# Eight-core attention kernel: order of the head on ScalarE and VectorE, and output slots, halves and maxima buffers at the end

## The diff under test

In the head, ScalarE sums three batches of group 1 before it casts group 3 and the fourth after it; it casts groups 4 and 5 ahead of the query and key weights, and group 6 ahead of the sums of group 3. VectorE makes the sums of group 8 after the second value piece of group 9; before, they stood ahead of that piece and of the centring of the key of group 1. At the end, the outputs of groups 61, 62 and 63 are written into input slots 1, 2 and 3 in place of the output ring, with waits on the last readers of those slots in place of the wait on an earlier store. The output of group 63 is made, and stored, in two halves of two batches; the second half is accumulated in another PSUM bank (the first of `t_banks`). The maxima get four slots in place of two, so that the scores of group 62 wait for the exponentials of groups up to 58 in place of those up to 60, and VectorE takes the first inverse of group 61 before the maxima of group 62.

```diff
--- before.py
+++ after.py
@@ -88,7 +88,7 @@
         v = sb("v", [N, V_RING, NH, GROUP, DPH])
 
         qk = sb("qk", [128, QK_RING, 2, GROUP, NH + 1, FH])
-        neg_max = sb("neg_max", [N, 2, NH, GROUP])
+        neg_max = sb("neg_max", [N, ROW_RING, NH, GROUP])
         row_sum = sb("row_sum", [N, ROW_RING, NH, GROUP])
         row_inv = sb("row_inv", [N, ROW_RING, NH, GROUP])
         attn = sb("attn", [N, ATTN_RING, NH, GROUP, N])
@@ -212,6 +212,10 @@
                 return o_bank if d % 2 == 1 else qk_bank
             return first_value_bank if d % 2 == 1 and d < GROUPS - 7 else o_bank
 
+        def last_output_bank(pair):
+
+            return (o_bank, t_banks[:, 0:BANK])[pair]
+
         def project_bank(s, which):
 
             if s >= SINGLE:
@@ -219,6 +223,10 @@
             if s < 2 and which == KEY:
                 return t_banks[:, s * BANK:(s + 1) * BANK]
             return o_bank if (s % 2 == 0 or s in (3, 5)) and which == KEY else qk_bank
+
+        def output_to(d):
+
+            return x_in[:, d % X_RING, :, :] if d >= GROUPS - OUT_RING else o_sb[:, d % OUT_RING, :, :]
 
         def shared(c):
 
@@ -266,7 +274,12 @@
 
             def store(e):
                 sp.wait_ge(o_copied, e + 1)
-                sp.dma_start(out[e], o_sb[:, e % OUT_RING, :, :]).then_inc(out_stored[e % OUT_RING], DMA)
+                sp.dma_start(out[e], output_to(e)).then_inc(out_stored[e % OUT_RING], DMA)
+
+            def store_half(e, pair):
+                sp.wait_ge(o_copied, e + pair + 1)
+                batches = slice(2 * pair, 2 * pair + 2)
+                sp.dma_start(out[e][:, batches, :], output_to(e)[:, batches, :]).then_inc(out_stored[e % OUT_RING], DMA)
 
             def cross(s):
                 sp.wait_ge(qk_copied, 2 * s + 2)
@@ -322,10 +335,13 @@
             token_values(GROUPS - 3)
             store(GROUPS - 7)
             token_values(GROUPS - 1)
-            for e in range(GROUPS - 6, GROUPS):
+            for e in range(GROUPS - 6, GROUPS - 1):
                 store(e)
+            store_half(GROUPS - 1, 0)
+            store_half(GROUPS - 1, 1)
             for r in range(OUT_RING):
-                sp.wait_ge(out_stored[r], DMA * ((GROUPS - 1 - r) // OUT_RING + 1))
+                halves = 1 if r == (GROUPS - 1) % OUT_RING else 0
+                sp.wait_ge(out_stored[r], DMA * ((GROUPS - 1 - r) // OUT_RING + 1 + halves))
 
         @block.gpsimd
         def _(pool):
@@ -393,9 +409,9 @@
                 act.wait_ge(x_loaded[a % X_RING], DMA * (a // X_RING + 1))
                 nc.scalar.copy(x_hi[:, a % SPLIT_RING, :, :], x_in[:, a % X_RING, :, :]).then_inc(hi_ready, 1)
 
-            def sums(u):
-
-                for b in range(GROUP):
+            def sums(u, batches=range(GROUP)):
+
+                for b in batches:
                     for g in range(NH):
                         at = u % SPAN * GROUP + b
                         if u < SPAN:
@@ -405,7 +421,8 @@
                         last = nc.scalar.activation(unused,
                                                     x_in[:, u % X_RING, b, g * FH:(g + 1) * FH], ACT.Copy,
                                                     accum_out=xsum[:, u // SPAN % 2, g, at:at + 1])
-                last.then_inc(xsum_share_ready, 1)
+                if b == GROUP - 1:
+                    last.then_inc(xsum_share_ready, 1)
 
             def attn_t_copy(d, pair):
                 act.wait_ge(attn_t_ready, 2 * d + pair + 1)
@@ -417,7 +434,7 @@
                 for b in range(GROUP):
                     last = nc.scalar.activation(
                         attn[:, c % ATTN_RING, g, b, :], score_banks(c)[:, g * BANK + b * N:g * BANK + (b + 1) * N], ACT.Exp,
-                        bias=neg_max[:, c % 2, g, b:b + 1], scale=1.0, accum_out=row_sum[:, c % ROW_RING, g, b:b + 1])
+                        bias=neg_max[:, c % ROW_RING, g, b:b + 1], scale=1.0, accum_out=row_sum[:, c % ROW_RING, g, b:b + 1])
                 last.then_inc(exp_done, 1)
 
             def token_exponentials(s):
@@ -440,16 +457,17 @@
             nc.scalar.copy(x_hi[:, 0, 2:4, :], x_in[:, 0, 2:4, :]).then_inc(hi_ready, 1)
             high_part(1)
             high_part(2)
+            sums(1, range(0, 3))
             high_part(3)
-            sums(1)
+            sums(1, range(3, GROUP))
+            high_part(4)
+            high_part(5)
             act.wait_ge(wqk_loaded, DMA)
             nc.scalar.mul(wqk[:, QUERY, :], wqk[:, QUERY, :], INV_SQRT).then_inc(wq_scaled, 1)
             act.wait_ge(wq_scaled, 1)
             nc.scalar.copy(wqk_hi[:, :, :], wqk[:, :, :]).then_inc(wqk_hi_ready, 1)
-            high_part(4)
-            high_part(5)
+            high_part(6)
             sums(3)
-            high_part(6)
             high_part(7)
             sums(5)
             high_part(8)
@@ -566,7 +584,7 @@
             def maxima(c):
                 dve.wait_ge(s_ready, c + 1)
                 for g in range(NH):
-                    nc.vector.tensor_reduce(neg_max[:, c % 2, g, :],
+                    nc.vector.tensor_reduce(neg_max[:, c % ROW_RING, g, :],
                                             score_banks(c)[:, g * BANK:(g + 1) * BANK].rearrange("p (b n) -> p b n", b=GROUP),
                                             AX.X, ALU.max, negate=True).then_inc(max_ready, 1)
 
@@ -587,11 +605,24 @@
 
                 dve.wait_ge(o_ready, d + 1)
 
-                wait(dve, out_stored[d % OUT_RING], DMA * (d // OUT_RING))
+                if d >= GROUPS - OUT_RING:
+                    dve.wait_ge(lo_ready, GROUPS - 1)
+                    dve.wait_ge(xsum_share_ready, scalar_sums(GROUPS - 1))
+                else:
+                    wait(dve, out_stored[d % OUT_RING], DMA * (d // OUT_RING))
                 nc.vector.tensor_tensor(
-                    o_sb[:, d % OUT_RING, :, :].rearrange("p b (h d) -> p b h d", h=NH),
+                    output_to(d).rearrange("p b (h d) -> p b h d", h=NH),
                     output_bank(d)[:, :].rearrange("p (b h d) -> p b h d", b=GROUP, h=NH),
                     vr[:, (d + 1) % VR_RING, NH:2 * NH, :, :].rearrange("p h b d -> p b h d"),
+                    ALU.add).then_inc(o_copied, 1)
+
+            def output_half(d, pair):
+                dve.wait_ge(o_ready, d + pair + 1)
+                batches = slice(2 * pair, 2 * pair + 2)
+                nc.vector.tensor_tensor(
+                    output_to(d)[:, batches, :].rearrange("p b (h d) -> p b h d", h=NH),
+                    last_output_bank(pair)[:, :].rearrange("p (b h d) -> p b h d", b=GROUP, h=NH)[:, batches, :, :],
+                    vr[:, (d + 1) % VR_RING, NH:2 * NH, batches, :].rearrange("p h b d -> p b h d"),
                     ALU.add).then_inc(o_copied, 1)
 
             def attn_t_copy(d, pair):
@@ -658,12 +689,13 @@
                 values(ub, 0)
                 if s == 0:
                     token_inverse(s)
-                    sums(SPAN)
                 else:
                     sums(s + SPAN + 3)
                     inverse(cb, 0)
                 centre(s + 1, KEY)
                 values(ub, 1)
+                if s == 0:
+                    sums(SPAN)
                 if s > 0:
                     inverse(cb, 1)
 
@@ -724,8 +756,8 @@
             a, b, c, d = range(GROUPS - 4, GROUPS)
             maxima(b)
             output(a - 3)
+            inverse(b, 0)
             maxima(c)
-            inverse(b, 0)
             attn_t_copy(a - 1, 0)
             inverse(b, 1)
             attn_t_copy(a - 1, 1)
@@ -744,7 +776,8 @@
             output(b)
             attn_t_copy(d, 1)
             output(c)
-            output(d)
+            output_half(d, 0)
+            output_half(d, 1)
 
         @block.tensor
         def _(pe):
@@ -824,7 +857,8 @@
             def scores(c):
                 pe.wait_ge(qk_crossed[c % QK_RING], 2 * DMA * (c // QK_RING + 1))
 
-                wait(pe, exp_done, 2 * (c - 1))
+
+                wait(pe, exp_done, 2 * (c - 3) if c == GROUPS - 2 else 2 * (c - 1))
                 if c % 2 == 1 and SINGLE - 1 <= c < GROUPS - 2:
                     wait_copied(pe, c - 4, 1)
                 if c == GROUPS - 2:
@@ -881,12 +915,17 @@
                 for b in range(GROUP):
                     if b % 2 == 0:
                         wait_copied(pe, d, b // 2)
+                    if (d, b) == (GROUPS - 1, 2):
+                        wait_copied(pe, d - 1, 1)
                     for h in range(NH):
                         for g in range(NH):
+                            to = last_output_bank(b // 2) if d == GROUPS - 1 else output_bank(d)
                             last = nc.tensor.matmul(
-                                output_bank(d)[half(g), b * A + h * DPH:b * A + (h + 1) * DPH],
+                                to[half(g), b * A + h * DPH:b * A + (h + 1) * DPH],
                                 attn_t[:, d % 2, b, g, h * FH:(h + 1) * FH], v[:, (d + 1) % V_RING, g, b, :],
```

(2 more changed lines are left out.)

## The program it belongs to

```python
unary = inputs @ unary_w.T + unary_b
unary_weight = softmax(unary, axis=1).reshape(bs * n_head, -1, 1)
query = (inputs @ wq_w.T + wq_b).reshape(bs * n_head, -1, dph)
key   = (inputs @ wk_w.T + wk_b).reshape(bs * n_head, -1, dph)
value = (inputs @ wv_w.T + wv_b).reshape(bs * n_head, -1, dph)
mu_query = query - query.mean(axis=1, keepdims=True)
mu_key   = key - key.mean(axis=1, keepdims=True)
pair_weight = softmax(einsum('bnd,bmd->bnm', mu_query, mu_key) / sqrt(dph), axis=2)
attn = unary_weight + pair_weight
output = (attn @ value).reshape(bs, -1, attn_dim) + inputs @ res_w.T + res_b
```

## The kernel as it stood

| | us |
|---|---|
| median of 3 runs | 402.22 (401.96 to 402.87) |
| the profiled execution's own time | 401.18 |
| its span (slowest core; the cores lie at 397.1 to 399.3) | 399.3 |
| TensorE busy | 390.4 (98%) |
| VectorE busy | 349.7 (88%) |
| ScalarE busy | 307.4 (77%) |
| GpSimd busy | 298.5 (75%) |
| share of TensorE in the chain that ended last | 88% |

### One profiled run, no edit

One profiled execution on the slowest core, in us unless ns is written; L12 is line 12 of the kernel. 1 busy time (PEld: TensorE's weight loads), 2 busy tenths in 40 slices (PEclk: granted clock), 3 DMA queues, 4 the chain that ended last, 5 costly groups with the idle time before them and its releaser, 6 DMA issues.

```text
span 399.3 us, 13560 instructions; the slowest of 8 cores (397.1 to 399.3 us)
## 1 busy us (share of the span) xinstructions
PE 390.4 (98%) x4816; PEld 355.7 (89%) x4816; DVE 349.7 (88%) x811; ACT 307.4 (77%) x1391; POOL 298.5 (75%) x580
## 2 busy tenths in 40 slices
PE   7999999999999999999999999999999999999996
PEld 6978899999998999999999999999999999887785
DVE  3999999998998999999999989999899898776686
ACT  4979878877686877867788676887768686797783
POOL 3856798777977777888777897777797777576682
PEclk9999999999999999999999999999999999999999
DMA  7537766768666777757686666786757654566674
GB/s 191 148 88 165 165 179 182 190 168 193 179 152 189 203 158 187 192 141 199 188 185 163 186 182 163 188 191 169 191 168 173 179 149 105 140 175 156 157 208 153
DMA packets 105012, 68.26 MB, mean 171 GB/s; under 512 B 71921, under 2 KB 88562, under 8 KB 104946
## 3 DMA queue, kind: packets, MB, share of 16 engines
q1 hardware_dynamic: 104944, 67.40, 65.3%
q10 hardware_dynamic: 2, 0.00, 0.0%
HBM read 17.04 MB, written 16.78 MB: 85 GB/s over the span
## 4 chain that ended last, share of the span: by engine, by line
PE 88%; DVE 5%; DMA 3%; issue 1%; SPq 1%; POOL 1%; ACT 0%; DVEq 0%
PE s_banks L843 9%; PE vru_banks L886 8%; PE t_banks L843 7%; PE o_bank L886 7%; PE t_banks L867 6%; PE qk_bank L786 6%; PE vru_banks L819 5%; PE vru_banks L821 5%; PE vru_banks L820 5%; PE qk_bank L787 5%; PE qk_bank L788 5%; PE vru_banks L867 4%; PE s_banks L867 3%; DVE vr L556 2%; PE s_banks L821 2%; PE s_banks L819 2%
## 5 line engine op out<-in xcount | busy, mean ns | idle before, releaser
L351 POOL TENSOR_SCALAR attn<-attn,row_inv,unary 128x128 f32<-128x128 f32 x504 | 217.6, 449 | 77.6 <-DVE row_inv L575 77.6
L418 ACT ACTIVATE attn<-s_banks,neg_max 128x128 f32<-128x128 f32 x256 | 89.9, 376 | 56.4 <-DVE neg_max L569 56.4
L418 ACT ACTIVATE attn<-t_banks,neg_max 128x128 f32<-128x128 f32 x248 | 88.3, 419 | 3.3 <-DVE neg_max L569 3.3
L340 POOL TENSOR_TENSOR x_lo<-x_in,x_hi 128x512 fp32r<-128x512 f32 x63 | 79.0, 1274 | 14.3 <-ACT x_hi L394 14.3
L540 DVE TENSOR_TENSOR qk<-qk_bank,offset 128x512 f32<-128x512 f32 x89 | 61.4, 690 | 13.4 <-PE qk_bank L788 12.0
L418 ACT ACTIVATION_READ_ACCUMULATOR attn<-t_banks,neg_max 128x1 f32 x248 | 64.2, 259 | 0.0
L556 DVE TENSOR_TENSOR vr<-vru_banks,bvru 128x512 f32<-128x512 f32 x89 | 61.4, 690 | 1.8 <-PE vru_banks L821 1.0
L418 ACT ACTIVATION_READ_ACCUMULATOR attn<-s_banks,neg_max 128x1 f32 x256 | 55.3, 216 | 0.0
L819 PE MATMUL vru_banks<-wvru_hi,x_lo 128*128 128x258 f32 x178 | 51.0, 286 | 2.3 <-DVE x_lo L529 1.4
L569 DVE TENSOR_REDUCE neg_max<-s_banks 128x4 f32<-128x512 f32 x64 | 41.2, 685 | 13.1 <-PE s_banks L843 13.1
L821 PE MATMUL vru_banks<-wvru_hi,x_hi 128*128 128x258 f32 x178 | 50.7, 285 | 0.0
(11 more groups left out here) (121 smaller groups left out, 903.3 us busy)
## 6 DMA issues: line engine op xcount, KB each, us to landing
x_in<-x SPq DMA_DIRECT2D x64, 256.0 KB, 4.4
qk<-qk SPq DMA_DIRECT2D x128, 128.0 KB, 3.2
out<-o_sb SPq DMA_DIRECT2D x64, 256.0 KB, 3.2
v<-vr SPq DMA_DIRECT2D x124, 128.0 KB, 4.0
v<-vr SPq DMA_DIRECT2D x8, 64.0 KB, 2.7
o_sb<-w_vru SPq DMA_DIRECT2D x1, 129.0 KB, 2.8
wqk<-w_qk SPq DMA_DIRECT2D x1, 128.0 KB, 5.7
o_sb<-b_vru ACTq DMA_DIRECT2D x1, 1.0 KB
```

Of the source, the lines that this page charges most:

```text
L340: nc.gpsimd.tensor_tensor(x_lo[:, a % SPLIT_RING, :, :], x_in[:, a % X_RING, :, :], x_hi[:, a % SPLIT_RING, :, :].bitcast(F32), ALU.subtra ...
L351: last = nc.gpsimd.tensor_scalar(attn[:, c % ATTN_RING, g, b, :], attn[:, c % ATTN_RING, g, b, :], row_inv[:, c % ROW_RING, g, b:b + 1], u ...
L418: last = nc.scalar.activation(attn[:, c % ATTN_RING, g, b, :], score_banks(c)[:, g * BANK + b * N:g * BANK + (b + 1) * N], ACT.Exp, bias=n ...
```

## Measured

Run time stayed within half a per cent, down by 0.36%.

| | before | after |
|---|---|---|
| median, same chip, 9 executions each | 402.38 us (401.11 to 402.88) | 400.68 us (399.88 to 402.28) |
| ratio | | 0.9964, 95% interval 0.9947 to 0.998 |
| both again in a later comparison, on one chip (28 and 12 executions) | 401.11 us | 400.09 us |
| ratio in that one | | 0.9976, 95% interval 0.9965 to 0.9987 |
| span of the profiled execution, slowest core | 399.3 us | 398.9 us |

The change is faster: by its ratio 1.4 us in the first comparison and 1.0 us in the second; the intervals overlap.

A forecast was written before the change was run, and what follows sets the result against it. TensorE, busy for 98% of the span, was taken as the bound, so gains count only where it waits or behind its last product. Head 0.45 plus end 0.5, about 0.95 us, gave 401.3 us, between 400.4 and 402.4.

The forecast's parts named there:

- The wait before group 10 belongs to VectorE, not to GpSimd: Head: TensorE's 0.73 us wait before group 10's first value product ends with VectorE's piece at 29.15, not GpSimd's low part.
- That the piece had to be out of its bank: Head: group 10's first value product needs group 9's second value piece out of its bank; VectorE finished that at 29.15.
- About 0.45 us of it kept, because the token weights come next: Head: TensorE could start near 28.7, but token weights it transposes next are ready only at 31.49, leaving about 0.45 us.
- A full TensorE carries it through: Behind the head: a full TensorE should carry the head's 0.45 us gain through.
- The way to the other side, a stall of 1.5 us from later sums and queries: Head: delayed group 3 sums and slot reload, or group 2 queries, pass 1.5 us on: 402.9 us; slower given 0.09.
- The earlier casts give nothing: Head, ScalarE: earlier casts bring no gain, since VectorE bounds the filling of the pipeline and GpSimd is ahead of it.
- The end, about 0.5 us: End: free slots gain 0.4 us; the extra store's issue costs some, the half-sized last transfer gives some; about 0.5 us.
- GpSimd's earlier weights and the four maxima buffers give nothing: End: GpSimd's last weights start 1.2 us sooner but bring nothing, TensorE having hardly a gap between 385.2 and 395.9.
- The sum: Whole kernel: 0.45 us from the head plus 0.5 us from the end, about 0.95 us, to 401.3 us.

## Looking back

### Why the prediction was right in its sum, and where its steps missed

**The main cause.** The largest part of the gain is one move on VectorE: the sums of group 8, 0.6 us of work, used to stand ahead of the last value piece of group 9, and TensorE waits for that piece before group 10. With this move alone the kernel took 0.9982 of the time before (0.9973 to 0.9991), 0.7 us less; all eight cores were shorter by 0.42 us in the mean, and the same 0.43 us shows in the profile between the first query product and the product 124 places behind it (17.96 to 17.99 us before, 17.54 to 17.59 with the move). The rest is the end: with the end's part alone the ratio was 0.9989 (0.9981 to 0.9998), 0.4 us, and 0.34 us in the mean of the cores. The move of the sums and the end together, without ScalarE's new order, gave 0.9974, and the whole change beside it 0.9976.

**The wait before group 10 belongs to VectorE, not to GpSimd: right.** The profile named GpSimd's low part as the releaser of the 0.73 us. The prediction went by the code, where the product waits for both engines, and by VectorE's end at 29.15, just before the product started at 29.29. The low part that GpSimd ended at 29.15 is that of group 11; the one that the product needs, of group 10, had ended at 27.91:

```profile
26.62 2.53 POOL L340 TENSOR_TENSOR x_lo<-x_in,x_hi 128x512 fp32r<-128x512 f32 x2 [4.19 <-ACT x_hi L394]
```

With the sums moved and GpSimd's program untouched the wait was 0.25 us on all eight cores, the product started before the low part of group 11 was done, and the profile named VectorE. A releaser is a guess where two events end together; which count the wait asks for, and which instruction brings it, decides.

**That the piece had to be out of its bank: wrong.** The product of group 10 writes `vru_banks`, and the piece that VectorE copied at 29.15 lay in `s_banks`; the last piece in `vru_banks`, the first of group 9, was copied at 27.24. What holds TensorE is the wait in the code, for a count of 20 pieces copied, where that bank needs 19. An estimate from these end times: with a count of 19 all that the product needs would have been there at 27.91, before TensorE was through with the products ahead of it at 28.56, and without any move on VectorE. No run tried it.

**About 0.45 us of it kept, because the token weights come next: right.** The wait before group 10 became 0.48 us shorter on the profiled cores, and 0.43 us of that was left behind the token weights. In the kernel after, TensorE transposes the token weights 0.10 us after ScalarE ended them (29.93 and 30.03).

**A full TensorE carries it through: right.** With the sums moved alone, the mean span of the cores fell by 0.42 us (standard error 0.11), as much as the head. Behind the head most of TensorE's idle time lies at two fixed places of its program, whether the kernel is changed or not; one core of the kernel before:

```profile
361.40 1.16 PE L843 MATMUL t_banks<-qk 64*128 64x128 f32 x15
363.63 0.27 PE L843 MATMUL t_banks<-qk 64*128 64x128 f32 x1 [1.07 <-issue]
```

The idle time stands between the 15th and the 16th product of one block, between which the code waits for nothing, and the profile names no releaser. It stands before TensorE's 4352nd product on 81 of the 88 profiled cores of all eleven kernels, 0.25 to 1.35 us long, and before its 4475th, again inside a block, on 83, 0.3 to 1.4 us long. What it is stays open. The slowest core of the profile after had 2.8 us of idle time behind the head in all, that of the profile before 1.3 us; so the two differ by only 0.4 us in span, while the medians differ by 1.0 to 1.7.

**The way to the other side, a stall of 1.5 us from later sums and queries: it did not come.** The fixed piece of TensorE's program that would hold it was 0.43 us shorter on every core.

**The earlier casts give nothing: not refuted in the time, wrong in the reason.** The prediction had GpSimd ahead of need, by the slowest core, whose first input came late (TensorE waited 1.40 us for it). On the seven other cores TensorE did wait for the low part of group 4, by 0.2 to 1.0 us; VectorE had a backlog that hid most of it. What ScalarE's new order does is to move a wait: with the old order VectorE waited over 0.1 us for group 4 on 6 of 40 cores and never for group 3, with the new one it never waited for group 4, and for group 3 on 16 of 32, by up to 0.51 us. By itself the new order gave a ratio of 1.0001 (0.999 to 1.0012), and taking it away from the whole change left 0.9974 beside 0.9976. The mean span of the cores was 0.26 us lower with it (standard error 0.08, over three comparisons), so that it gives nothing at all is not shown. It pays where the load of group 3 is late: with that load issued 0.9 us later, the offsets of group 0 came 0.77 us sooner in the mean of the cores with it than without.

The Trainium skill, "TensorE: Matmul & The Clock Gate", in "Architectural detail: the array is 16× 32×32, not 1× 128×128", says that the queues of ScalarE and VectorE are strictly first in, first out. The traces agree: with the load of group 3 late, the cast of group 4 started only behind the sums and the weights written ahead of it, 3.09 us after the start of the cast of group 3 in the old order (10.23 and 13.32), and 1.00 us after it in the new (9.55 and 10.55).

**The end, about 0.5 us: the right size, with a wrong picture of who waits.** The prediction took VectorE's 0.88 us wait for a store, on the slowest core, as what sets the end. Five of eight cores had such a wait, but on three of them, and on the three without one, TensorE's last product set the last output all the same, 0.74 us before VectorE was through; the store delayed it on the two slowest cores alone, by 0.2 to 0.3 us. In the five other profiled kernels with the old slots it did so on 16 of 40 cores, by 0.02 to 0.5 us. The slots alone brought the time from the last product to VectorE's last instruction to 0.74 us on all cores, where most had been; the halves brought it to 0.47. SyncE takes back part of that: it is still issuing the first half, and issues the second 0.21 us after VectorE is done, in place of 0.03. All in all the stretch behind the last product went from 3.36 us to between 3.09 and 3.17 in the mean of the cores. The term was 0.5 us; the time gave 0.4 with the end alone (0.1 to 0.8 by its interval), of which 0.2 to 0.3 shows behind the last product.

The half-sized last transfer is worth little: from issue to landing it took 2.00 to 2.09 us (medians of the cores, four kernels with the halves), the whole one 2.04 to 2.18 (seven kernels without). The Trainium skill, "DMA: Bandwidth & Descriptors", in "Anatomy of one DMA — SWDGE (gpsimd) path", has about 2.0 us fixed and bytes over 436 GB/s for another issuing path; by that estimate half of 256 KB would save 0.3 us, and the measured medians, some 0.1 us apart, decide here.

**GpSimd's earlier weights and the four maxima buffers give nothing: right.** In the kernel after, GpSimd starts its last weights at 382.68 us in place of 384.39 and ends them where it did, 4.5 us before TensorE's last product ends, because in between it waits for inverses of later groups, by 0.76 to 0.87 us each time. With the end's part alone, TensorE's stretch from its 4300th to its last product was 34.67 us in the mean of the cores and not less than the 34.35 before; without its idle time it is 32.9 to 33.0 us in both. The four buffers were not tried alone.

**The sum.** 0.45 and 0.5 made 0.95 us. Measured were 1.4 us in the first comparison (ratio 0.9964, 0.9947 to 0.998) and 1.0 us in the second. The forecast lies inside both intervals. The further 0.5 us of the first comparison has no cause that the runs settle. On one chip the head alone, with ScalarE's new order, had come out at 1.0 us, which with the 0.4 of the end would make 1.4; on the other ScalarE's order showed nothing in the time.

### What to carry to other kernels

Read a wait from the count that the code asks for and the end time of the instruction that brings it, ask whether a lower count would do, and look at every core before a wait of the slowest one is priced. Work that nothing needs soon, such as sums for a later span, goes behind the instruction that another engine waits for. Where the time is that of the slowest of eight cores and a few tenths of a microsecond are at stake, a part should be tried alone and taken away from the whole, before its gain is believed.

### What was not expected of the hardware

Loads issued alike land apart: the input of group 0, issued at 1.2 us on every core, landed between 4.2 and 6.1 us on the eight cores of the kernel before, that of group 3, issued at 2.6 us, between 8.1 and 9.3. One late load set the whole head of a core: the core with the late group 3 waited 1.42 us on ScalarE, 1.79 on GpSimd, 1.01 on TensorE and 0.56 on VectorE, one behind the other:

```profile
9.37 0.62 ACT L394 CAST x_hi<-x_in 128x512 fp32r<-128x512 f32 x1 [1.42 <-DMA x_in<-x]
...
13.15 2.52 POOL L340 TENSOR_TENSOR x_lo<-x_in,x_hi 128x512 fp32r<-128x512 f32 x2 [1.79 <-ACT x_hi L394]
...
14.48 0.39 PE L819 MATMUL t_banks<-wvru_hi,x_lo 128*128 128x258 f32 x1 [1.01 <-POOL x_lo L340]
...
15.51 0.69 DVE L556 TENSOR_TENSOR vr<-t_banks,bvru 128x512 f32<-128x512 f32 x1 [0.56 <-PE t_banks L821]
```

The idle time at two fixed places late in TensorE's program, told above, is larger than the gain of the whole change. The five profiled cores that had it at neither place took 32.2 to 32.4 us from the 4300th to the last product, the other 83 took 33.4 to 35.6.
